# Layer 0's opening in a four-layer kernel: transfers reordered and split, two PSUM banks more, x turned ahead of ctx

## The chip, the cores and the metric

The kernel runs on all 8 cores of one Trainium2 chip; each core works on its own four sequences, and nothing is exchanged. A time is the device time of one execution in microseconds, that of the slowest core. TensorE does the matrix products, VectorE (DVE) and ScalarE (ACT) the elementwise work, GpSimd (POOL) some of it too, and SyncE (SP) issues most transfers.

## The reference

Four layers on x of 32 sequences x 64 tokens x 256, with a second input `ctx` of the same shape. Only layer 0 is touched by the change in its arithmetic's place, the others by the order of their steps.

```python
def _L0_xattn_ref(x, state, ...):                  # RWKV-like; state is ctx
    xn = _ln(x, ln1_w, ln1_b)
    sx = _token_shift(xn, state[:, i1])
    xxx = tanh((xn + sx * maa_x) @ maa_w1).reshape(b, l, 5, 1, 32)
    xxx = matmul(xxx, maa_w2).reshape(b, l, 5, E)
    x5 = xn[:, :, None] + sx[:, :, None] * (maa_stack + xxx)
    w = exp(-exp(time_decay + tanh(x5[:, :, 1] @ decay_w1) @ decay_w2))
    r, k, v = x5[:, :, 3] @ Wr.T, x5[:, :, 0] @ Wk.T, x5[:, :, 2] @ Wv.T
    g = silu(x5[:, :, 4] @ Wg.T)
    def step(s, rkvw):                             # over 64 tokens, a state of 8 x 8 for each of 32 heads
        a = k_t[..., None] * v_t[..., None, :]
        out = einsum('bhk,bhkd->bhd', r_t, u * a + s)
        return (a + w_t[..., None] * s, out)
    ...                                            # group norm, gate, Wo, then a small FFN
x = _L0(x, ctx); x = _L1(x, ctx)                   # attention of 16 heads of 16 over ctx
x = _L2(x, ctx)                                    # attention over channels, 1x1 convolutions
x = _L3(x, ctx, ctx)                               # two cross attentions of 16 heads x 128, and an FFN of 1024
```

## The kernel before

Each core holds 4 sequences, 256 tokens, as two tiles of 128 tokens or, turned, as two halves of 128 channels. Each engine's program is woven by hand from parts: part a is layer 0's opening, r its scan, s its tail, e what layers 1 and 2 need of ctx, b layer 1, c layer 2, l, q, p, v and o layer 3, k the keys and values of layer 3 (16 pairs of heads, all of ctx alone, so they are work that can stand anywhere), and on GpSimd and ScalarE w and x the splitting of weights into a high and a low part. A part is a list of steps, and the table `TAKE` holds one string for each engine: the letter at a place says which part does its next step there. An engine runs its steps in that order and stops at each wait, so a step behind a waiting one waits too.

Layer 0's opening (part a) runs so. SyncE loads x, ctx, the first constants, the weights of kv pair 0, the low-rank weights (`in_lora`), the other constants, kv pair 1, the eight 256x256 weights of layer 0 in one transfer (`in_sq`, 2 MB), then the states; GpSimd loads `spread` (512 KB, the matrices by which a value of a head is spread over its rows) before anything else. TensorE turns ctx and x (step names "ctx", "x"; lines of 429), ScalarE writes ctxT and xs, VectorE makes z. "lora in" (z by maa_w1, 4 products, shown as 8 records) goes to bank A0, ScalarE takes its tanh, and five "lora out i" (2 products each) go to banks A1, R0, R1, A0, A1. VectorE and GpSimd make five mixes of them ("mixp i", "mix i"). Then "decay in" (bank A0), "k" (A1), "v" (R1), "decay out" (A0), "r" (A1), "g" (A0), which wait for the reader of the bank as well as for their mix. Between them stand steps of part k: "keys m h" is 2 products (4 records, `ps<-ctxT,kv_ring`), "values m h" too (`ps<-kv_ring,ctxT`); and "fold values", two small products of constants.

The scan (part r) goes over d = 0 to 7. For each d TensorE makes "spread d" (two products of 128x512, `ps<-v_hi,spread` and `ps<-v_lo,spread`), VectorE multiplies it by k ("kv d", L1221) and scans over the tokens ("scan d", L1229), GpSimd multiplies the result by r ("read d", L1489), and TensorE sums over heads ("collect 0" and "collect 1", four reads each, `ps<-first_area,consts_sb` on 32 columns). scan d also waits for read d - 2, spread d for kv d - 1. VectorE adds the bias to a pair's values in "values m" (L1355).

## Time and profile before

| | |
|---|---|
| median of 3 runs | 245.25 us (244.2 to 247.46) |
| the profiled execution's own time | 245.11 us |
| its span on the slowest core, core 4 | 243.3 us |
| spans of the eight cores | 236.7 to 243.3 us |
| TensorE busy | 214.4 us, 88% of the span |
| VectorE, ScalarE, GpSimd busy | 53%, 48%, 43% |
| moved by DMA on one core | 29.96 MB |

A record in the timelines is one pass of a product; an fp32 product of 128x128 by 256 columns is two. Rows of one kind are merged, "x8" is their count, and the bracket at the end holds the engine's idle time before the row and what ended it. Starts are in us from the span's start. Such a row can overlap the next by 0.1 to 0.2 us, since the ends of products are modelled.

### The profile page before, as it was taken

How to read it: one execution, taken by the hardware profiler on the slowest of the kernel's cores; microseconds unless marked ns; L12 is line 12 of the kernel's file. 1: busy time of each engine (PE TensorE's matmuls, PEld its weight loads, DVE VectorE, ACT ScalarE, POOL GpSimd, SP SyncE). 2: the span in 40 equal slices, each digit the busy share in tenths (PEclk: the TensorE clock that was granted, in tenths of full speed). 3: DMA queues.
4: the chain of work that ended last, by engine and by line, in shares of the span. 5: the costliest groups of instructions: out<-in, count | busy, mean ns of one | idle time of the engine just before them, and what ended most of it. 6: DMA issues, size and time to landing. Idle time of an engine off the chain costs nothing.

```text
span 243.3 us, 5412 instructions; the slowest of 8 cores (236.7 to 243.3 us)
## 1 busy us (share of the span) xinstructions
PE 214.4 (88%) x2125; PEld 180.8 (74%) x2125; DVE 130.1 (53%) x273; ACT 116.3 (48%) x256; POOL 104.8 (43%) x102
## 2 busy tenths in 40 slices
PE   0579999788999998989867999999988999989695
PEld 0426778455877788877757899989978898878694
DVE  2115658984564399355563446876434558745401
ACT  2300164314241408546825567677376776671730
POOL 5001605481111556635674375245766563235400
PEclk9999999999999999999996899999999999999999
DMA  6997741202266565644262222223724222225001
GB/s 137 293 352 197 203 131 36 97 2 66 107 123 125 156 164 155 197 148 129 100 205 87 86 89 89 89 103 117 222 92 168 86 89 89 89 89 174 3 0 43
DMA packets 10697, 29.96 MB, mean 123 GB/s; under 512 B 2352, under 2 KB 3248, under 8 KB 10416
## 3 DMA queue, kind: packets, MB, share of 16 engines
q1 hardware_dynamic: 10528, 29.09, 40.6%
q0 software_dynamic: 144, 0.52, 0.8%
q8 instruction: 17, 0.28, 0.5%
q14 instruction: 8, 0.07, 0.1%
HBM read 29.35 MB, written 0.26 MB: 122 GB/s over the span
## 4 chain that ended last, share of the span: by engine, by line
PE 54%; DVE 16%; DMA 7%; ACT 7%; issue 6%; POOL 5%; DVEq 4%; SPq 1%; ACTq 0%; POOLq 0%
PE ps L424 50%; DMA first_area<-in_lora 5%; DVE first_area L1229 4%; POOL w_lo L1523 3%; DMA raw<-in_qow 2%; DVEq L1224 2%; PE ps L853 2%; DVE second_area L1167 1%; POOL rs L1455 1%; PE ps L429 1%; ACT w_hi L1130 1%; ACT probs L1044 1%; SPq L369 1%; ACT spread L1117 1%; PE ps L638 1%
## 5 line engine op out<-in xcount | busy, mean ns | idle before, releaser
L1523 POOL TENSOR_TENSOR w_lo<-raw,w_hi 128x512 fp32r<-128x512 f32 x54 | 69.1, 1297 | 52.1 <-ACT w_hi L1130 52.1
L1130 ACT CAST w_hi<-raw 128x512 fp32r<-128x512 f32 x54 | 32.3, 623 | 10.7 <-DMA raw<-in_qow 3.6
L424 PE MATMUL ps<-first_area 128*128 128x256 f32 (+4 forms) x100 | 24.5, 444 | 2.4 <-DMA first_area<-in_lora 1.3
L1516 POOL TENSOR_TENSOR vb<-vrow 128x256 f32<-128x256 f32 x16 | 11.7, 729 | 29.7 <-DVE v L1355 16.5
L424 PEld LDWEIGHTS ps<-first_area 128*128 128x128 f32 (+4 forms) x100 | 16.5, 206 | 9.7 <-issue 2.1
L1444 DVE SCALAR_TENSOR_TENSOR c_lo<-ps,consts_sb,spread 128x256 fp32r<-128x256 f32 x32 | 14.0, 478 | 9.7 <-ACT spread L1117 9.7
L1097 ACT ACTIVATE second_area<-ps,consts_sb 128x256 f32<-128x256 f32 x32 | 13.4, 470 | 8.2 <-PE ps L424 8.2
L424 PE MATMUL ps<-v_hi,w_hi 128*128 128x256 f32 x80 | 14.9, 310 | 1.9 <-ACT v_hi L1066 1.7
L1117 ACT ACTIVATE spread<-ps,consts_sb 128x256 fp32r<-128x256 f32 x32 | 13.4, 470 | 6.4 <-PE ps L424 6.4
L424 PE MATMUL ps<-ctxT,kv_ring 128*128 128x256 f32 x56 | 16.1, 424 | 0.3 <-DMA kv_ring<-in_kvw 0.3
L1489 POOL TENSOR_TENSOR first_area<-first_area 128x512 f32<-128x512 f32 x8 | 10.1, 1270 | 12.8 <-ACT first_area L942 7.5
L429 PE MATMUL ps<-consts_sb,second_area 128*128 128x128 f32 x24 | 4.3, 309 | 12.3 <-DMA consts_sb<-in_consts 8.5
L424 PE MATMUL ps<-kv_ring,ctxT 128*128 128x256 f32 x56 | 14.9, 395 | 0.0
L1058 ACT COPY kT<-ps 128x512 f32<-128x512 f32 x16 | 9.4, 584 | 11.5 <-PE ps L424 11.5
L1376 DVE TENSOR_REDUCE r<-ps 128x4 f32<-128x260 f32 x16 | 6.8, 423 | 14.0 <-PE ps L424 14.0
L1355 DVE TENSOR_TENSOR v<-ps,vb 128x512 f32<-128x512 f32 x16 | 10.9, 683 | 5.9 <-PE ps L424 5.9
L424 PE MATMUL ps<-v_hi,w_lo 128*128 128x256 f32 x80 | 13.2, 289 | 0.4 <-POOL w_lo L1523 0.4
L424 PEld LDWEIGHTS ps<-v_hi,w_hi 128*128 128x128 f32 x80 | 11.2, 196 | 3.2 <-ACT v_hi L1066 1.3
L424 PE MATMUL ps<-v_lo,w_hi 128*128 128x256 f32 x80 | 13.2, 288 | 0.4 <-DVE v_lo L1383 0.4
L424 PEld LDWEIGHTS ps<-ctxT,kv_ring 128*128 128x128 f32 x56 | 11.1, 209 | 3.2 <-issue 1.0
L429 PEld LDWEIGHTS ps<-consts_sb,second_area 128*128 128x128 f32 x24 | 2.9, 153 | 13.3 <-DMA consts_sb<-in_consts 8.5
L424 PEld LDWEIGHTS ps<-kv_ring,ctxT 128*128 128x128 f32 x56 | 10.7, 197 | 2.6 <-issue 0.9
(175 smaller groups left out, 465.6 us busy)
## 6 DMA issues: line engine op xcount, KB each, us to landing
raw<-in_qow SPq DMA_DIRECT2D x16, 512.0 KB, 3.6
raw<-in_kvw SPq DMA_DIRECT2D x9, 512.0 KB, 4.9
vrow<-in_vrows SPq DMA_DIRECT2D x16, 256.0 KB, 4.1
kv_ring<-in_kvw SPq DMA_DIRECT2D x7, 512.0 KB, 4.2
first_area<-in_sq SPq DMA_DIRECT2D x1, 2048.0 KB, 19.3
raw<-in_fc SPq DMA_DIRECT2D x4, 512.0 KB, 3.5
second_area<-in_sq SPq DMA_DIRECT2D x1, 1024.0 KB, 10.4
consts_sb<-in_consts SPq DMA_DIRECT2D x1, 834.0 KB, 13.7
```

Of the source, the lines that this page charges most:

```text
L424: return pe.matmul(out, lhsT, rhs, start=start, stop=stop, **kw)
L429: last = pe.transpose(chan(bank)[:, c, j * P:(j + 1) * P], src[:, j, c * P:(c + 1) * P], eye)
L1058: act.copy(kT3[:, 2 * m:2 * m + 2, :, 0:L].rearrange("p hd b l -> p (hd b) l"), ps[:, KB, :].rearrange("p (n l) -> p n l", l=L)).then_inc( ...
L1097: last = act.activation(qT[:, m % 2, hd], chan(QB)[:, hd], ACT.Identity, bias=of_head("bq", m, hd))
L1117: last = act.activation(c_hi[:, m % 2, hd].rearrange("p (t q) -> p t q", t=J), mixed_values[:, :, hd, :], ACT.Identity, bias=of_head("bias ...
L1130: act.copy(w_hi[half][:, n % SPLIT_RING], raw_half(n, half)).then_inc(s[f"hi_made_{half}"], 1)
L1229: ve.tensor_tensor_scan(sc[:, d % 2].rearrange("p c t -> p (c t)"), wsh.rearrange("p c b l -> p (c b l)"), ps[:, PRODUCTS, :], 0.0, ALU.mu ...
L1355: ve.tensor_tensor(v3[:, :, 2 * m:2 * m + 2, :].rearrange("p h hd x -> p h (hd x)"), tok(VB3), vb[:, m % 2:m % 2 + 1, :].broadcast_to([P, ...
L1444: last = ve.scalar_tensor_tensor(lo, mixed_values[:, :, hd, :], col[:, at:at + 1], hi.bitcast(F32), ALU.add, ALU.subtract)
L1489: gp.tensor_tensor(pr[:, d % Q], rT, sc[:, d % 2], ALU.mult).then_inc(GR.sem, GR.one(f"read {d}"))
L1516: gp.tensor_tensor(vb[:, m % 2, :], vrow[:, 0, :], vrow[:, 1, :], ALU.subtract).then_inc(s["vb_made"], 1)
L1523: gp.tensor_tensor(w_lo[half][:, n % SPLIT_RING], raw_half(n, half), w_hi[half][:, n % SPLIT_RING].bitcast(F32), ALU.subtract)\
```

## The change

It does these things:

- SyncE's first transfers stand in another order: x, first constants, ctx, `in_lora`, kv pair 0, then of layer 0's weights Wk and Wv, then Wr, the states, kv pair 1, the other constants, and the other five weights. They have semaphores of their own (`wkv_in`, `wr_in`, `wa_in`). The sum of the bytes is the same.
- GpSimd issues the transfer of `spread` in a step of its own ("d") behind mix 0, when `in_lora` has landed.
- "x" is turned ahead of "ctx", and ScalarE writes xs ahead of ctxT.
- "lora out 4" goes to bank B0 instead of A1, "decay in" and "decay out" to B1 instead of A0, exp(decay) to `bon` instead of `sx`. Waits for mixp 0, mixp 4 and for "decay e" move from these steps to g (mixp 3), to the turn of cn in part e (mixp 4) and to "fold values" (decay e).
- "k" stands ahead of "decay in".
- All strings of `TAKE` but the counts of their letters are new.

```diff
 TAKE = {
     "tensor":
-        "aakaaaakkaakaiaaaakrekrarerkrkrkrrkrerrkskseskksekkkskkkssskkbkbkbkkkbkkkkkkkkkbkbkbkbbbkbkkkkkkckkc"
+        "aakakaaakaaaaaaaerkikrrekrkkrarrrkrkerrkskskkskkskkekskekssskkbkbkbkkbkkbkkkkkkkbkkbkbbbkbkkkkkkkckk"
...
-        LORA_OUT = (A1, R0, R1, A0, A1)
+        LORA_OUT = (A1, R0, R1, A0, B0)
...
             load(x_in, (xres[:], xt))
+            load(cols_in, (consts_sb[:, :FIRST_CONSTS], consts[:, :FIRST_CONSTS]))
             load(c_in, (cin, ct))
-            load(cols_in, (consts_sb[:, :FIRST_CONSTS], consts[:, :FIRST_CONSTS]))
+            load(lora_in, (lora_sb, lora))
             load_kv(0)
-            load(lora_in, (lora_sb, lora))
+            load(wkv_in, (wsq_a[:, 1:3], sq[:, 1:3]))
+            load(wr_in, (wsq_a[:, 0:1], sq[:, 0:1]))
+            load(s0_in, *((s0[:, c], s0_dram[:, c]) for c in HALVES))
+            load_kv(1)
             load(rest_in, (consts_sb[:, FIRST_CONSTS:], consts[:, FIRST_CONSTS:]))
-            load_kv(1)
-            load(wa_in, (wsq_a, sq[:, 0:SQ_A]))
-            load(s0_in, *((s0[:, c], s0_dram[:, c]) for c in HALVES))
+            load(wa_in, (wsq_a[:, 3:], sq[:, 3:SQ_A]))
...
+                yield "k"
+                pe.wait_ge(wkv_in, 16)
+                pe.wait_ge(*mixed_at(MK))
+                to_channels(A1, W["Wk"], mix[:, MK]).then_inc(PA.sem, PA.one("k"))
                 yield "decay in"
-                pe.wait_ge(VA.sem, VA.at("mixp 3"))
                 pe.wait_ge(*mixed_at(MW))
                 for c in HALVES:
-                    last = mm(ps[0:DLORA, A0, 0:T], dw1[:, c, :], mix[:, MW, c, :], c == 0, c == 1)
+                    last = mm(ps[0:DLORA, B1, 0:T], dw1[:, c, :], mix[:, MW, c, :], c == 0, c == 1)
                 last.then_inc(PA.sem, PA.one("decay in"))
-                yield "k"
-                pe.wait_ge(wa_in, 16)
-                pe.wait_ge(*mixed_at(MK))
-                pe.wait_ge(VA.sem, VA.at("mixp 4"))
-                to_channels(A1, W["Wk"], mix[:, MK]).then_inc(PA.sem, PA.one("k"))
...
                 yield "g"
+                pe.wait_ge(wa_in, 16)
+                pe.wait_ge(VA.sem, VA.at("mixp 3"))
                 pe.wait_ge(*mixed_at(MG))
-                pe.wait_ge(AA.sem, AA.at("decay e"))
                 to_channels(A0, W["Wg"], mix[:, MG]).then_inc(PA.sem, PA.one("g"))
...
                 yield "fold values"
                 pe.wait_ge(cols_in, 16)
                 pe.wait_ge(rest_in, 16)
+                pe.wait_ge(AA.sem, AA.at("decay e"))
...
+            def part_d():
+                yield "spread"
+                gp.wait_ge(lora_in, 16)
+                gp.dma_start(spread[:], spread_rows).then_inc(spread_in, 16)
...
-            gp.dma_start(spread[:], spread_rows).then_inc(spread_in, 16)
```

TensorE, from the program's start to spread 0 (here `128x128 x4` are the turns, `ps<-ctxT,kv_ring` keys, `ps<-kv_ring,ctxT` values, `32x256` the second part of lora in, `64x256` decay in, `consts_sb` alone the fold, and all other rows of `ps<-first_area` the low-rank and 256x256 products). Before:

```order
L429 MATMUL ps<-consts_sb,second_area 128x128 x4
L429 MATMUL ps<-consts_sb,first_area 128x128 x4
L424 MATMUL ps<-ctxT,kv_ring 128x256 x2
L424 MATMUL ps<-first_area 128x256 x2
L424 MATMUL ps<-first_area 32x256 x2
L424 MATMUL ps<-first_area 128x256 x6
L424 MATMUL ps<-ctxT,kv_ring 128x256 x2
L424 MATMUL ps<-kv_ring,ctxT 128x256 x2
L424 MATMUL ps<-first_area 128x256 x4
L424 MATMUL ps<-kv_ring,ctxT 128x256 x2
L424 MATMUL ps<-first_area 64x256 x2
L424 MATMUL ps<-consts_sb 128x128
```

and now:

```order
L431 MATMUL ps<-consts_sb,first_area 128x128 x4
L431 MATMUL ps<-consts_sb,second_area 128x128 x4
L426 MATMUL ps<-ctxT,kv_ring 128x256 x2
L426 MATMUL ps<-first_area 128x256 x2
L426 MATMUL ps<-first_area 32x256 x2
L426 MATMUL ps<-ctxT,kv_ring 128x256 x2
L426 MATMUL ps<-first_area 128x256 x6
L426 MATMUL ps<-kv_ring,ctxT 128x256 x2
L426 MATMUL ps<-first_area 128x256 x8
L426 MATMUL ps<-first_area 64x256 x2
L426 MATMUL ps<-first_area 128x256 x10
L431 MATMUL ps<-consts_sb,second_area 128x128 x4
```

x's turn stands ahead of ctx's, keys 0 1 moved from behind lora out 2 to ahead of lora out 0, k from behind decay in to ahead of it, and values 0 1 and the fold moved out of the stretch.

TensorE, from the last projection to spread 2. Before:

```order
L424 MATMUL ps<-first_area 128x256 x14
L424 MATMUL ps<-ctxT,kv_ring 128x256 x2
L424 MATMUL ps<-v_hi,spread 128x512
L424 MATMUL ps<-v_lo,spread 128x512
L429 MATMUL ps<-consts_sb,second_area 128x128 x4
L424 MATMUL ps<-ctxT,kv_ring 128x256 x2
L424 MATMUL ps<-v_hi,spread 128x512
L424 MATMUL ps<-v_lo,spread 128x512
```

and now:

```order
L426 MATMUL ps<-first_area 128x256 x10
L431 MATMUL ps<-consts_sb,second_area 128x128 x4
L426 MATMUL ps<-v_hi,spread 128x512
L426 MATMUL ps<-v_lo,spread 128x512
L426 MATMUL ps<-kv_ring,ctxT 128x256 x2
L426 MATMUL ps<-consts_sb 128x128
L426 MATMUL ps<-consts_sb 128x1
L426 MATMUL ps<-ctxT,kv_ring 128x256 x2
L426 MATMUL ps<-v_hi,spread 128x512
L426 MATMUL ps<-v_lo,spread 128x512
```

The turn of cn (128x128 x4) stands ahead of spread 0, and values 0 1, the fold and keys 1 0 between spread 0 and spread 1.

GpSimd, from the first reciprocal deviation to the second read (L1478/L1484 are mixes, L1489/L1495 reads, `masku` the mask). Before:

```order
L1538 DMA spread<-in_spread_rows 128x1024
L1455 ISA
L1455 TENSOR_TENSOR rs<-mv,minus_half 128x2
L1478 TENSOR_TENSOR first_area<-first_area 128x512 x3
L1509 TENSOR_TENSOR kT<-consts_sb 128x64 x2
L1455 TENSOR_TENSOR rs<-mv,minus_half 128x2
L1516 TENSOR_TENSOR vb<-vrow 128x256
L1489 TENSOR_TENSOR first_area<-first_area 128x512
L1516 TENSOR_TENSOR vb<-vrow 128x256
L1489 TENSOR_TENSOR first_area<-first_area 128x512 x6
```

and now:

```order
L1456 TENSOR_TENSOR rs<-mv,minus_half 128x2
L1515 TENSOR_TENSOR kT<-consts_sb 128x64 x2
L1484 TENSOR_TENSOR first_area<-first_area 128x512
L1461 DMA spread<-in_spread_rows 128x1024
L1456 TENSOR_TENSOR rs<-mv,minus_half 128x2
L1484 TENSOR_TENSOR first_area<-first_area 128x512 x2
L1522 TENSOR_TENSOR vb<-vrow 128x256
L1495 TENSOR_TENSOR first_area<-first_area 128x512 x2
L1502 TENSOR_SCALAR second_area<-masku 128x256
L1504 TENSOR_SCALAR second_area<-second_area 128x256
L1522 TENSOR_TENSOR vb<-vrow 128x256
```

The DMA of `spread` moved from the first place to behind mix 0, and the mask from behind the scans to between read 1 and read 2.

## Rows read from the trace of the kernel before

**Rows 1.** The page's slices of the span, 40 of 6.08 us, core 4: busy tenths and GB/s.

```profile
PE   0579999788999998989867999999988999989695
...
DMA  6997741202266565644262222223724222225001
GB/s 137 293 352 197 203 131 36 97 2 66 107 123 125 156 164 155 197 148 129 100 205 87 86 89 89 89 103 117 222 92 168 86 89 89 89 89 174 3 0 43
```

**Rows 2.** Span and mean granted clock by core.

```profile
core 2: 236.7 us, clock 0.993
core 3: 241.6 us, clock 0.979
core 4: 243.3 us, clock 0.986
...
core 6: 242.6 us, clock 0.986
```

**Rows 3.** Timeline of TensorE, core 4: start, us, engine, line, tiles, count, idle before.

```profile
8.50 1.12 PE L429 MATMUL ps<-consts_sb,second_area 128*128 128x128 f32 x4 [8.50 <-DMA consts_sb<-in_consts]
...
14.11 3.92 PE L424 MATMUL ps<-first_area 128*128 128x256 f32 x8 [1.26 <-DMA first_area<-in_lora]
18.76 2.10 PE L424 MATMUL ps<-first_area 32*128 32x256 f32 x12 [0.73 <-ACT first_area L918]
20.79 2.08 PE L424 MATMUL ps<-ctxT,kv_ring 128*128 128x256 f32 x4
...
34.30 1.03 PE L424 MATMUL ps<-ctxT,kv_ring 128*128 128x256 f32 x4
...
55.10 1.07 PE L424 MATMUL ps<-first_area,consts_sb 128*32 128x256 f32 x16 [1.08 <-POOL first_area L1489]
```

**Rows 4.** The same, core 6.

```profile
13.15 3.92 PE L424 MATMUL ps<-first_area 128*128 128x256 f32 x8 [0.77 <-DMA first_area<-in_lora]
17.80 1.16 PE L424 MATMUL ps<-first_area 32*128 32x256 f32 x12 [0.73 <-ACT first_area L918]
18.89 1.13 PE L424 MATMUL ps<-ctxT,kv_ring 128*128 128x256 f32 x4
...
21.88 1.13 PE L424 MATMUL ps<-kv_ring,ctxT 128*128 128x256 f32 x4
23.27 1.08 PE L424 MATMUL ps<-first_area 128*64 128x256 f32 x4 [0.26 <-DVE first_area L1193]
24.28 0.61 PE L424 MATMUL ps<-consts_sb 128*128 128x128 f32 x4
25.17 6.67 PE L424 MATMUL ps<-first_area 128*128 128x256 f32 x28 [0.29 <-DVE first_area L1193]
31.68 1.03 PE L424 MATMUL ps<-ctxT,kv_ring 128*128 128x256 f32 x4
```

**Rows 5.** The same, core 3.

```profile
14.75 2.08 PE L424 MATMUL ps<-first_area 128*128 128x256 f32 x8 [0.85 <-DVE first_area L1172]
...
31.43 1.03 PE L424 MATMUL ps<-ctxT,kv_ring 128*128 128x256 f32 x4
```

**Rows 6.** The same, core 2.

```profile
29.84 1.03 PE L424 MATMUL ps<-ctxT,kv_ring 128*128 128x256 f32 x4
```

**Rows 7.** DMA issues, core 4: tiles, engine, count, KB, us from issue to landing.

```profile
first_area<-in_lora SPq DMA_DIRECT2D x1, 608.0 KB, 11.4
spread<-in_spread_rows POOLq DMA_DIRECT2D x1, 512.0 KB, 13.2
```

**Rows 8.** Timeline of VectorE, core 4.

```profile
32.75 0.68 DVE L1355 TENSOR_TENSOR v<-ps,vb 128x512 f32<-128x512 f32 x1
...
36.95 1.22 DVE L1229 TENSOR_TENSOR_SCAN first_area<-first_area,ps 128x512 f32<-128x512 f32 x1
...
39.11 1.22 DVE L1229 TENSOR_TENSOR_SCAN first_area<-first_area,ps 128x512 f32<-128x512 f32 x1
```

**Rows 9.** Stretch, us; busy us (records) of PE, PEld, DVE, ACT, POOL; clock, DMA; core 4.

```profile
80.00:126.00 46.00, 42.65 (x401) 36.65 (x399) 26.36 (x48) 25.01 (x51) 27.36 (x27) 1.00 0.52 152
```

More of the change, by code:

```diff
@@ L299, in program @@
         mixed_values = ps[:, CB:CB + 2, 0:T].rearrange("p t (hd q) -> p t hd q", hd=2)
-        x_in, c_in, cols_in, rest_in, lora_in, wa_in, s0_in, spread_in, mask_in, wb_in, brow_in = (sem(n + "_loaded") for n in (
-            "x", "ctx", "first_constants", "other_constants", "lora", "weights_a", "states", "spread", "mask", "weights_b", "rows"))
+        x_in, c_in, cols_in, rest_in, lora_in, wkv_in, wr_in, wa_in, s0_in, spread_in, mask_in, wb_in, brow_in = (sem(n + "_loaded") for n in (
+            "x", "ctx", "first_constants", "other_constants", "lora", "weights_k_v", "weights_r", "weights_a", "states", "spread", "mask", "weights_b", "rows"))
         kv_in = [sem(f"kv_weights_loaded_{i}") for i in range(KV_RING)]
@@ L316, in program @@
         DVE_ADDS = (1, 3)
-        PA = Steps(sem("tensor_a_steps"), ["ctx", "x", "lora in"] + [f"lora out {i}" for i in range(MIX)]
-                   + ["decay in", "k", "v", "decay out", "r", "g"])
-        AA = Steps(sem("scalar_a_steps"), ["ctxT", "xs", "th", "dl", "kT", "v hi", "decay e", "wsh", "rT", "vT", "gate tanh"])
+        PA = Steps(sem("tensor_a_steps"), ["x", "ctx", "lora in"] + [f"lora out {i}" for i in range(MIX)]
+                   + ["k", "decay in", "v", "decay out", "r", "g"])
+        AA = Steps(sem("scalar_a_steps"), ["xs", "ctxT", "th", "kT", "dl", "v hi", "decay e", "wsh", "rT", "vT", "gate tanh"])
         VA = Steps(sem("vector_a_steps"), ["xn", "z"]
@@ L490, in part_a @@
                 for m in HALVES:
[L491 removed]
+                    last = mm(chan(B1)[:, m, :], dw2[:, m * P:(m + 1) * P], dl)
                 last.then_inc(PA.sem, PA.one("decay out"))
                 yield "r"
+                pe.wait_ge(wr_in, 16)
                 pe.wait_ge(*mixed_at(MR))
@@ L905, in part_a @@
             def part_a():
+                yield "xs"
+                act.wait_ge(PA.sem, PA.at("x"))
+                affine_turned(xs, A1, "ln1_w", "ln1_b")
+                act.wait_ge(PA.sem, PA.at("ctx"))
+                act.copy(xs[:, :, :, 0:1], seq2(chan(A0))[:, :, :, 1:2]).then_inc(AA.sem, AA.one("xs"))
                 yield "ctxT"
-                act.wait_ge(PA.sem, PA.at("ctx"))
-                act.copy(xs[:, :, :, 0:1], seq2(chan(A0))[:, :, :, 1:2])
                 for c in HALVES:
@@ L918, in part_a @@
                 act.activation(th[0:LORA, 1, :], ps[0:LORA, A0, T:], ACT.Tanh).then_inc(AA.sem, AA.one("th"))
-                yield "dl"
-                act.wait_ge(PA.sem, PA.at("decay in"))
-                act.activation(dl, ps[0:DLORA, A0, 0:T], ACT.Tanh).then_inc(AA.sem, AA.one("dl"))
                 yield "kT"
@@ L924, in part_a @@
                 act.copy(kT, chan(A1)).then_inc(AA.sem, AA.one("kT"))
+                yield "dl"
+                act.wait_ge(PA.sem, PA.at("decay in"))
+                act.activation(dl, ps[0:DLORA, B1, 0:T], ACT.Tanh).then_inc(AA.sem, AA.one("dl"))
                 yield "v hi"
```

38 lines of the change are left out of this document (16 added, 22 removed).

## The prediction

> **What bounds the kernel now.** I read the page's slices first [rows 1]: TensorE is busy nine tenths from the fourth slice on, and the holes are in the first 12 us, while the DMA engines are full (digits 6, 9, 9). So the opening is a matter of what has landed, and after it TensorE's own order. The profiled execution took 245.11 us, 1.8 more than core 4's span of 243.3; the median of the runs shown is 245.25, so a span is turned into a time by adding 1.8. A measurement of this kernel can tell about 2% from no change.
>
> Next the cores side by side [rows 2]. They run one program, and their spans differ by 6.6 us. The timelines of TensorE [rows 3 to 6] show why. Call L the start of the products "lora out 0" (12 records, 32x256), and R the end of layer 0's projections, which is the start of "keys 1 0" behind the row of 28. R is 34.30 on core 4, 31.68 on core 6, 31.43 on core 3, 29.84 on core 2. Span less R is 209.0, 210.9, 210.2 and 206.9: what comes after R takes the same on all within 4 us, so an opening that is shorter shows in the span nearly one for one. Here lies the term that decides.
>
> What sets R: on core 4 the rows before 14.11 wait for DMAs, last for in_lora, which landed 11.4 us after its issue [rows 3, 7]. "Lora in" then takes 3.92 us for 8 records, on core 3 the same row takes 2.08 [rows 5]: I read this as the lower of TensorE's two clock levels, 1.2 GHz, on core 4 and the upper, 2.4, on core 3, by the twofold duration of the same eight records. Core 4 stays at the lower clock until about 22.9 (the keys, four records from 20.79, 2.08 against 1.13 on core 6), which is why its L to R is 15.54 and core 6's 13.88 [rows 3, 4].
>
> **The change part by part.**
>
> *Landings.* In the new order in_lora stands ahead of kv pair 0 on SyncE's queue, and TensorE still has "keys 0 0" ahead of "lora in". So "lora in" no longer waits for in_lora but for kv pair 0 and the 2.1 us of keys at the low clock. Ahead of kv 0's end stand 256 + 160 + 256 + 608 + 512 = 1792 KB, exactly what stood ahead of in_lora's end before. What is gone is the competitor: GpSimd's transfer of "spread", 512 KB, which was in flight for the first 13.2 us after its issue ahead of everything GpSimd does for layer 0 [rows 7]. Call K the landing of kv 0. Upper bound: no later than in_lora now, 14.1 on core 4. Lower bound: if nothing runs ahead of it, 1.83 MB at the rates of the slices (0.83 MB in the first 6.1 us, then 293 GB/s) are in at 9.5 [rows 1]. I take 2.0 less than in_lora now, near the middle: 12.0 on core 4; 11.1 on core 6, whose lora in began behind in_lora at 13.15 [rows 4]; 11.8 on core 3, where in_lora was in by 13.9 at the latest (14.75 less the 0.85 of waiting for VectorE [rows 5]).
>
> *x ahead of ctx.* x's turn needs the first constants, which landed at 8.5 on core 4 and stand second in the queue now, not third. The two turns took 2.0, and between them and lora in at 14.1, which waited for its DMA, ScalarE's and VectorE's steps had 3.6 at most [rows 3]. With x first they can start 1.0 sooner: 8.5 + 1.1 + 3.6 = 13.2 at the latest, before K + 2.1 = 14.1. So the turn of the order is hidden behind kv 0; with K at 9.5 the two would meet.
>
> *From K to L.* Keys 0 0 2.1, lora in 3.9 (low clock, as on core 4; bound 2.1), then "keys 0 1" is put ahead of lora out 0: 1.0 at the high clock, 2.1 at the low one, of which the tanh hid 0.73 before as idle time. I take the high clock from there. L = K + 7.0: core 6 18.1 (now 17.80), core 3 18.8 (17.56), core 4 19.0 (18.76). So up to here nothing is won; it is lost 0.2 to 1.3.
>
> *From L to R.* On core 6 this is 13.88 [rows 4]. Out of it go keys 0 1 (1.13), values 0 1 (1.13), the fold (0.61) and the two waits of 0.26 and 0.29 on VectorE, which the own banks for the last rank (B0) and the decay (B1) and the order k, decay, v end; 3.4, less 0.2 by which rows overlap: 10.7 is left. k needs mix 0 about 2.5 after L (one VectorE step, one of GpSimd) and comes at 3.1; its weights, split off, land 512 KB behind kv 0, long before. R = L + 10.7: core 6 28.8 (-2.9), core 3 29.5 (-1.9), core 4 29.7 (-4.6, since its low clock until 22.9 goes too).
>
> *The scan stage.* The moved 2.7 us (values 0 1, fold, keys 1 0) come back between spread 0 and spread 1, and g behind spread 4. One period of kv and scan is 2.16 (the scans start at 36.95 and 39.11 [rows 8]); TensorE has about 1.4 free in each. Walking the new order through: spread 1, 4 and 5 come 0.15 to 0.25 late, and VectorE has "values 0" (0.68 [rows 8]) between scan 1 and kv 2 where it stood ahead of the scans in idle time. The steps for kv, values and the weights done by collect 1 are the same set before and after. I make it +0.7 (bounds 0 and +3: if each filler in turn holds the next spread). The mask on GpSimd now stands between read 1 and read 2; scan 4 waits for read 2 only, so up to one period of it is covered.
>
> *Spread.* Its DMA is now issued behind mix 0, about L + 2.5, 21.3 on core 3, and spread 0 needs it by R + 1.1, 30.6. It has 9.3 us. Alone, 512 KB at the 352 GB/s of slice three is 1.5 us; in its old company it took 13.2 [rows 7], which would be 34.5. The queue empties about 30 (slices four to six, at 197 to 131 GB/s, are not full), so I take 0.4 late; bounds 0 and +3.9. Nothing passes it: TensorE takes its queue in order, and every filler stands behind spread 0.
> The Trainium skill, "DMA: Bandwidth & Descriptors", section on queues, rings and completion order, has each DMA engine take turns between the queues it has work for, packet by packet. By that spread would get half of the bandwidth, land in about 3 us, and this term would be 0. The row speaks against a fair share (512 KB in 13.2 us is 40 GB/s out of about 300), so I keep the 0.4.
>
> *Afterwards.* Up to x2 the fillers are shifted: one "values" half more stands ahead of x2 (values 5 0), 0.4 of it on the path, its work saved later: -0.6. In the attention of layer 1 TensorE idles 3.35 of 46 us [rows 9]; there "turn 0" now stands behind the first third of pair 7 instead of behind all of it, with exp 0 ahead of keys 7 on ScalarE. I take -0.6 of the 3.35 (bounds 0 and -1.5).
>
> *Sum.* +0.7 + 0.4 - 0.6 - 0.6 = -0.1, the same on all cores. Spans: core 6 242.6 - 2.9 - 0.1 = 239.6; core 3 241.6 - 2.0 = 239.6; core 4 243.3 - 4.7 = 238.6. The slowest, 239.6, plus 1.8: **241.4 us**, 1.6% below now.
>
> **The rivals.**
>
> *A: the landings and the clock are better than taken.* K at 9.5 makes lora in start at 11.6 instead of 13.2 to 13.9 (-1.6 to -2.3), and lora in at the high clock saves 1.9 more. For it: without the gap before lora in TensorE runs on from keys 0 0, and core 3 had the high clock there already [rows 5]. Against: core 4 ran it at the low clock after just as much work. One of the two gives 239.6, both 237.7; I put it at 239.0.
> By the Trainium skill, "TensorE: Matmul & The Clock Gate", part 1, the array is throttled by default and sustained work releases it. Keys, lora in and keys again without a gap would by that rule bring the clock up inside lora in, which is this rival's second half.
>
> *B: the gain is given back in the scans.* TensorE is full from slice four on [rows 1]; 2.7 us of fillers plus g come into a stage where each spread has only 1.4 us of room. If they cost their length in the chain (+3 instead of +0.7), 243.7; with the later orders bringing nothing, 244.5. Against: walked through step by step, the room of eight periods holds them.
>
> *C: slower than before.* Spread lands as slowly as it did, 34.5, and TensorE stands 3.9 at spread 0 with all fillers behind it. That takes back 3.5; where such a stop lets the clock fall, the rows that follow run at half speed as from 20.79 on core 4 (+1). 241.4 + 3.5 + 1.0 = 245.9. It decides from a landing of about 34.8 on core 3 without the clock. For it: its row; against: by then most of the queue is through.
>
> *D: the opening isn't what sets the span.* Then the time stays near 245. The four cores speak against it.
>
> **Chances.** Forecast 0.47, A 0.25, B 0.17, C 0.08, D 0.03. Range 238.6 to 245.2: it leaves out the better half of A and C. Below 240.35 (over 2% faster) lie most of A and a little of the forecast, 0.25; above 250.2 only a C with a fallen clock all along, 0.03; within 0.72.
>
> **What would show it.** TensorE's lora in starts at 13 to 14 behind kv_ring, not behind in_lora; L is no earlier than now; R is 28.8 to 29.7 on the slow cores; the time from R to collect 1 (16 records, 128x256 on 32 columns, behind read 7) grows from 20.8, which is 55.10 less 34.30 on core 4 [rows 3], to about 21.5; spread 0 waits for its DMA under 1 us; span less R stays 206 to 211. I am wrong if lora in starts before 12 (A), if a row v_hi,spread waits for in_spread_rows for some us (C), or if span less R grows by over 2 (B).

## The result, and the profile after

The changed kernel took 248.75 us (median of four runs, 248.26 to 250.09), the kernel before beside it 245.64. The ratio is 1.013, 95% interval 1.009 to 1.018. Measured again at the end (e11 below) the ratio was 1.009 (1.005 to 1.013). So it is about 1% slower where I had forecast 1.6% faster, and lies outside my range.

The profiled execution took 249.18 us; its slowest core is core 6. Of the page, the slices (40 of 6.18 us, busy tenths, then the granted clock in tenths and what the DMA engines did):

```profile
PE   0399878989999999997859899999999999988795
...
PEclk9999979999999999999795999999999999999799
DMA  4999841503745457474522222316625222234001
GB/s 115 293 259 230 255 75 67 110 17 104 163 67 178 141 117 208 122 122 131 209 87 85 85 87 87 87 30 185 191 111 172 87 85 87 89 96 160 4 0 42
```

Two places are new: slice six (31 to 37 us), with PE at 7 and the clock at 7, and slices 19 and 20 (111 to 124 us), with PE at 7 and 8 and the clock at 7 in the second of them. PE in [rows 1] has its 8 and 9 at both. The first is the stop at spread, the second the one in layer 2. The hole in slices 21 and 22 isn't new: [rows 1] has its 6 and 7 there. The cores, to be laid beside [rows 2]:

```profile
core 2: 242.0 us, clock 0.986
core 3: 246.5 us, clock 0.965
core 4: 240.7 us, clock 0.986
...
core 6: 247.4 us, clock 0.966
```

Core 4 gained 2.6 us, core 6 lost 4.8, core 3 4.9. TensorE on core 6 (start, us, engine, line, tiles, count, idle before), which answers to [rows 4]:

```profile
11.93 2.07 PE L426 MATMUL ps<-ctxT,kv_ring 128*128 128x256 f32 x4 [2.60 <-DMA kv_ring<-in_kvw]
13.80 3.37 PE L426 MATMUL ps<-first_area 128*128 128x256 f32 x8
17.09 1.13 PE L426 MATMUL ps<-ctxT,kv_ring 128*128 128x256 f32 x4
18.15 1.15 PE L426 MATMUL ps<-first_area 32*128 32x256 f32 x12
...
29.31 0.60 PE L431 MATMUL ps<-consts_sb,second_area 128*128 128x128 f32 x4
32.72 0.50 PE L426 MATMUL ps<-v_hi,spread 128*128 128x512 f32 x1 [2.81 <-DMA spread<-in_spread_rows]
33.06 0.39 PE L426 MATMUL ps<-v_lo,spread 128*128 128x512 f32 x1
33.29 1.50 PE L426 MATMUL ps<-kv_ring,ctxT 128*128 128x256 f32 x4
34.59 0.85 PE L426 MATMUL ps<-consts_sb 128*128 128x128 f32 x4
35.30 2.00 PE L426 MATMUL ps<-ctxT,kv_ring 128*128 128x256 f32 x4
```

The opening is as forecast: lora in behind kv_ring and not behind in_lora, L at 18.15, R (now the 0.60 us row) at 29.31. Then TensorE stands 2.81 us for spread, and the rows behind it run at up to twice their length (2.00 for four records that take 1.03 at full clock [rows 3]). The granted clock of core 6 is 0.84 from 31 to 35 us, 0.74 from 35 to 39 and 1.00 again from 39 to 43; core 4, which waits 1.78 us, keeps 1.00 throughout.

The other loss is at 110 to 118 us, in layer 2, where the softmax of p2 is scaled. VectorE, GpSimd and TensorE of core 4, after:

```profile
110.76 3.61 DVE L1345 TENSOR_SCALAR probs<-probs,red 128x256 f32<-128x256 f32 x4
114.29 0.16 DVE L1341 RECIPROCAL red<-red 128x4 f32<-128x4 f32 x1
114.53 1.14 DVE L1345 TENSOR_SCALAR probs<-probs,red 128x256 f32<-128x256 f32 x4
...
110.67 0.74 POOL L1522 TENSOR_TENSOR vb<-vrow 128x256 f32<-128x256 f32 x1 [1.33 <-DVE v L1356]
111.37 1.32 POOL L1529 TENSOR_TENSOR w_lo<-raw,w_hi 128x512 fp32r<-128x512 f32 x1
112.88 1.34 POOL L1529 TENSOR_TENSOR w_lo<-raw,w_hi 128x512 fp32r<-128x512 f32 x1 [0.19 <-ACT w_hi L1131]
...
114.42 3.39 PE L687 MATMUL ps<-consts_sb,probs 128*128 128x128 f32 x16 [2.28 <-DVE probs L1345]
```

The same in the kernel before, where p2's first four instructions met an idle GpSimd:

```profile
114.75 1.14 DVE L1344 TENSOR_SCALAR probs<-probs,red 128x256 f32<-128x256 f32 x4
...
108.65 0.74 POOL L1516 TENSOR_TENSOR vb<-vrow 128x256 f32<-128x256 f32 x1 [1.51 <-DVE v L1355]
109.35 3.74 POOL L1523 TENSOR_TENSOR w_lo<-raw,w_hi 128x512 fp32r<-128x512 f32 x3
116.64 0.73 POOL L1516 TENSOR_TENSOR vb<-vrow 128x256 f32<-128x256 f32 x1 [3.55 <-DVE v L1355]
```

The first group of four takes 3.61 us while GpSimd works beside it and the second 1.14 when GpSimd has stopped. The first four take 0.79, 1.365, 0.34 and 1.35 us one by one: GpSimd has three instructions there, each holds up one of VectorE's until it ends, and the 0.34 us one falls into GpSimd's gap of 0.19. All eight cores show it. TensorE stops 2.27 to 2.29 us for these four, and on all eight cores its granted clock over 112 to 122 us is 0.83 to 0.85: the 16 records take 3.39 us here, where the kernel before has 1.09 us for each eight.

VectorE and GpSimd meet in the same way where layer 3's first input is normalised, and this they do in both kernels on all eight cores. The kernel before, core 4:

```profile
125.81 2.61 DVE L1167 TENSOR_SCALAR second_area<-xres,mv,rs 128x256 f32<-128x256 f32 x2 [0.80 <-POOL rs L1455]
125.73 2.53 POOL L1523 TENSOR_TENSOR w_lo<-raw,w_hi 128x512 fp32r<-128x512 f32 x2
128.47 0.66 PE L429 MATMUL ps<-consts_sb,second_area 128*128 128x128 f32 x4 [2.67 <-DVE second_area L1167]
```

The same two instructions take 0.73 us later in the kernel, with GpSimd idle. This meeting explains nothing of the difference, but it is a cost of the same kind that neither kernel avoids; no run moves it.

For every kernel I took the same marks from the eight timelines and averaged them over the cores of its profiled execution, in us (the eight cores of one profile differ by some 3 us in L and by up to 4.5 in layer 3 on). L is the start of lora out 0; "scans" is from the first to the last start of the eight scans; "layer 2" is from the statistics of x3 to those of layer 3's first input; the last column is the mean span, the one ahead of it the median time's ratio to before.

| kernel | L | L to scan 0 | scans | scan 7 to x3 | layer 2 | layer 3 on | ratio | span |
|---|---|---|---|---|---|---|---|---|
| before | 17.39 | 16.90 | 15.55 | 52.33 | 18.68 | 119.51 | 1 | 240.4 |
| after | 18.05 | 15.24 | 17.23 | 52.45 | 20.62 | 120.01 | 1.013 | 243.6 |
| e1 | 19.30 | 13.82 | 16.14 | 52.69 | 20.44 | 120.29 | 1.001 | 242.7 |
| e2 | 17.78 | 14.89 | 16.99 | 52.40 | 17.71 | 120.01 | 0.997 | 239.8 |
| e3 | 17.71 | 15.95 | 17.59 | 52.50 | 18.66 | 119.47 | 1.004 | 241.9 |
| e4 | 19.31 | 13.80 | 16.14 | 52.42 | 17.81 | 120.12 | 0.987 | 239.6 |
| e5 | 16.65 | 17.06 | 15.56 | 52.79 | 17.92 | 120.06 | 0.995 | 240.0 |
| e6 | 17.46 | 13.83 | 16.13 | 52.58 | 18.00 | 119.96 | 0.983 | 238.0 |
| e7 | 17.46 | 13.80 | 16.86 | 52.43 | 18.20 | 119.44 | 0.987 | 238.2 |
| e8 | 17.31 | 15.20 | 16.15 | 52.50 | 17.75 | 119.93 | 0.984 | 238.8 |
| e9 | 17.56 | 13.80 | 16.14 | 52.44 | 18.67 | 119.68 | 0.989 | 238.3 |
| e10 | 17.31 | 13.85 | 16.13 | 52.50 | 20.40 | 120.45 | 0.996 | 240.6 |
| e11 | 17.54 | 15.08 | 17.22 | 52.41 | 20.65 | 120.60 | 1.009 | 243.5 |

From before to after the mean span grows by 3.2: L +0.7, L to scan 0 -1.7, scans +1.7, layer 2 +1.9, the rest +0.6.

### The profile page after: what moved, and what is told of

Same layout as the page of the kernel before. It is cut to its first block, busy times and chain, and to the rows that moved or that the text cites. A ratio compares the mean times of both kernels' runs of the same rounds, so it can differ in the third digit from the quotient of the medians.

```text
span 247.4 us, 5412 instructions; the slowest of 8 cores (240.7 to 247.4 us)
## 1 busy us (share of the span) xinstructions
PE 215.6 (87%) x2125; PEld 183.6 (74%) x2125; DVE 129.9 (52%) x273; ACT 117.0 (47%) x256; POOL 105.3 (43%) x102
## 4 chain that ended last, share of the span: by engine, by line
PE 57%; DVE 15%; DMA 8%; issue 6%; POOL 6%; ACT 4%; DVEq 2%; SPq 1%; POOLq 0%; ACTq 0%
PE ps L426 53%; DMA spread<-in_spread_rows 5%; DMA kv_ring<-in_kvw 4%; POOL first_area L1495 2%; DVE probs L1345 2%; DVE second_area L1168 2%; POOL w_lo L1529 2%; PE ps L855 1%; PE ps L431 1%; POOL rs L1456 1%; DVE c_lo L1445 1%; DVE second_area L1379 1%; ACT second_area L1072 1%; DVE st L1157 1%; DVE r L1430 1%
## 5 line engine op out<-in xcount | busy, mean ns | idle before, releaser
L426 PE MATMUL ps<-first_area 128*128 128x256 f32 (+4 forms) x100 | 23.0, 406 | 0.2 <-POOL first_area L1484 0.2
L1495 POOL TENSOR_TENSOR first_area<-first_area 128x512 f32<-128x512 f32 x8 | 10.1, 1273 | 12.5 <-DVE first_area L1230 10.9
L426 PEld LDWEIGHTS ps<-v_hi,w_hi 128*128 128x128 f32 x80 | 11.8, 207 | 2.0 <-ACT v_hi L1067 1.3
L426 PEld LDWEIGHTS ps<-v_lo,w_hi 128*128 128x128 f32 x80 | 11.4, 199 | 0.8 <-DVE v_lo L1384 0.6
L426 PE MATMUL ps<-second_area,v 64*64 64x64 f32 x512 | 11.1, 224 | 0.9 <-DVE c_lo L1445 0.8
```

What stands on the lines that cost most here:

```text
L426: return pe.matmul(out, lhsT, rhs, start=start, stop=stop, **kw)
L1495: gp.tensor_tensor(pr[:, d % Q], rT, sc[:, d % 2], ALU.mult).then_inc(GR.sem, GR.one(f"read {d}"))
```

## The experiments

**e1: spread issued first again.**

```diff
             def part_d():
                 yield "spread"
-                gp.wait_ge(lora_in, 16)
-                gp.dma_start(spread[:], spread_rows).then_inc(spread_in, 16)
...
+            gp.dma_start(spread[:], spread_rows).then_inc(spread_in, 16)
             weave("gpsimd", ...
```

> The changed kernel with one thing undone: the transfer of spread is issued again as GpSimd's first act, everything else stays. Theory (late spread): in the changed kernel TensorE waits 1.0 to 2.8 us for spread at spread 0, and where the wait is 2.3 us or more (cores 1, 3 and 6) its clock falls and the scans take 18.26 us in place of 16.6. So here the wait at spread 0 is under 0.3 us, scan 0 to scan 7 is 16.6 us on all eight cores, and the whole is 1.3 to 2.5 us shorter on the slowest core, less up to 0.7 us if kv 0 lands later for it: 246.2 to 248.1, likeliest 247.2. Rival (order): the scan stage is longer because of the rows woven between the scans, and the wait only stands where TensorE would wait for scan 0 anyhow; then cores 1, 3 and 6 keep about 18.3 us and the whole stays at 248.3 to 249. Layer 2's stage (stats of x3 to the start of layer 3) stays at 20.5 to 20.9 in both.

Measured: 245.99 us, ratio 1.001 (0.998 to 1.004), just under the range expected. No core waits for spread, and the scans take 16.14 us on all eight, none 18.3: the late transfer was the cause, not the order. The price stands in the L column, 1.25 us later than after. On core 6:

```profile
12.54 2.08 PE L426 MATMUL ps<-ctxT,kv_ring 128*128 128x256 f32 x4 [3.98 <-DMA kv_ring<-in_kvw]
...
30.96 0.48 PE L426 MATMUL ps<-v_hi,spread 128*128 128x512 f32 x1
```

kv 0 is waited for 3.98 us in place of 2.60. So the early spread takes from kv 0 what it took from in_lora before. The gain of e1 isn't at scan 0 (33.1 us in e1, 33.3 after) but in the scans.

Layer 2 was left as it was here, and its cores part. VectorE's p2 0 takes 3.62 us and TensorE stops for it for 2.27 us on core 1 and 2.28 on core 3. The engines' busy time over the same ten microseconds, with the granted clock in the third column from the end as in [rows 9], is on core 1 and then on core 3:

```profile
113.00:123.00 10.00, 8.61 (x56) 7.42 (x56) 4.42 (x13) 4.86 (x8) 3.61 (x5) 0.83 0.45 136
...
113.00:123.00 10.00, 6.88 (x56) 5.54 (x55) 6.23 (x13) 4.95 (x10) 5.16 (x5) 1.00 0.41 134
```

Layer 2 takes 20.57 us on core 1 and 19.66 on core 3. Four cores of e1 and two of e10 keep the clock behind this stop, all six at 19.65 to 19.69. So the price of the collision has two parts, the stop itself and the fall of the clock behind it.

**e2: GpSimd keeps off while p2 is scaled.**

```diff
                     gp.wait_ge(s[f"hi_made_{half}"], n + 1)
+                    if n == 5 and half == 1:
+                        gp.wait_ge(VC.sem, VC.at("p2 1"))
```

> The changed kernel with one wait more: GpSimd holds its low part 5 of the second half until VectorE has finished p2 1, so that GpSimd computes nothing while VectorE scales the four quarters of p2 0 and of p2 1. Theory (collision): the four TENSOR_SCALAR of p2 0 take 3.6 us because GpSimd's TENSOR_TENSOR on w_lo run at the same time and only one of the two gets at the memory; without them they take 1.1 to 1.2 us, TensorE's wait ahead of turn2 0 falls from 2.3 to under 0.8 us, the clock doesn't fall there, the stage from the stats of x3 to the start of layer 3 takes 18.5 to 19.2 us in place of 20.5 to 20.9, and the whole is 1.6 to 2.2 us shorter, 246.5 to 247.1. If the late low parts hold up TensorE later, 0.5 us of it comes back. Rival (TensorE's order): turn2 0 and turn2 1 stand back to back and TensorE has nothing to lay between, so it waits whatever VectorE does: the stage stays over 20 us and the whole at 248.3 to 249.3.

Measured: 245.16 us, ratio 0.997 (0.993 to 1.000), more than 1% below the changed kernel. TensorE's order is untouched, so the rival falls: the wait went with the collision. VectorE, GpSimd and TensorE on core 0:

```profile
111.53 1.58 DVE L1345 TENSOR_SCALAR probs<-probs,red 128x256 f32<-128x256 f32 x4
...
113.36 1.14 DVE L1345 TENSOR_SCALAR probs<-probs,red 128x256 f32<-128x256 f32 x4
...
111.45 0.73 POOL L1522 TENSOR_TENSOR vb<-vrow 128x256 f32<-128x256 f32 x1 [1.34 <-DVE v L1356]
114.64 5.17 POOL L1531 TENSOR_TENSOR w_lo<-raw,w_hi 128x512 fp32r<-128x512 f32 x4 [2.46 <-DVE probs L1345]
...
113.17 1.09 PE L687 MATMUL ps<-consts_sb,probs 128*128 128x128 f32 x8 [0.24 <-DVE probs L1345]
```

The vb that is left beside p2 0 still costs 0.44 us (1.58 against 1.14). I had sized the gain too small, since I expected layer 2 to go back to the 18.7 us of before; it went to 17.71. So the new order is itself worth about 1.0 us in layer 2 (against e3 below; e3 has no such wait, and its p2 1 meets one vb, 1.47 us in place of 1.14), and the collision costs 2.9: 2.0 by the stop (19.66 where e1 keeps its clock, 17.70 here) and 0.9 or more by the clock behind it. From layer 3 on the new order is 0.5 us longer in the table (120.01 against 119.47), which is within the scatter of the cores.

**e3: before's order from x3 on.** The tables of all four engines are the changed kernel's up to x3 and those of before behind it; of TensorE's, where "mn" (c) goes back ahead of the keys of pair 10:

```diff
-        "...kbkkkkkkkckk"  "cckkkkkkkkcckckkkkkl..."
+        "...kbkkkkkkckkc"  "kkckkkkckkckkkckkkkk..."
```

> The changed kernel up to x3, and from there on (layer 2's normalised tokens, layers 2 to 4) the order of before on all four engines. Theory (collision): GpSimd's low parts then stand beside p2 as they did before, the four TENSOR_SCALAR take 1.1 us, the stage to layer 3 is 18.5 to 19.0 us, the stages after it lose their 0.5 us too, and the whole is 246.0 to 246.8. If it comes out 0.5 us or more below the run with the added wait, the rest of the reweaving costs that much by itself; if above it, the reweaving was worth that much. Rival: the loss in layer 2 comes from the raw weights or the transfers arriving otherwise than before, not from the order; then the stage stays over 20 us and the whole at 248 to 249.

Measured: 247.54 us, ratio 1.004 (1.000 to 1.008), above the range. Layer 2 is at 18.66, as expected, without any wait added: the order decides whether the collision comes about. The rest of the miss is spread again. In the profile four cores waited 2.3 to 4.3 us for it (scans 18.1 to 18.95).

**e4: both e1 and e2.**

> Both edits of the first two runs together: spread issued first, and low part 5 of the second half held until p2 1. If the two causes are separate and add, the whole is 2.9 to 4.2 us below the changed kernel, 244.5 to 245.8, likeliest 245.3, no slower than the kernel before. If the second cause only shows because the first shifted the work against the transfers, the sum is less than its parts: over 246.

Measured: 243.16 us, ratio 0.987 (0.983 to 0.991), below the range expected. The two causes are separate and add: the table has 16.14 in the scans and 17.81 in layer 2. It is faster than either kernel.

**e5: the opening and the scans of before, with e4's tail.** The kernel before, its transfers and banks included, with the changed kernel's tables from x3 on and e2's wait.

> The kernel before up to x3 (its transfers, banks and orders), then the changed kernel's order from x3 on, with GpSimd's low part 5 held until p2 1 as in e2. It prices the change's opening and scans: the rest is that of e4. Theory: the changed order behind x3 is worth about 1 us by itself once the collision is gone (stats of x3 to the start of layer 3: 17.7 us in e2, 18.7 us in before), so this kernel is 1.0 to 2.2 us faster than before, ratio 0.991 to 0.996, likeliest 0.993, and slower than e4 (0.987) by what the opening with an early spread is worth, 0.5 to 1.8 us. Rival: the changed opening is worth nothing even with spread early, as layer 1 and 2 take up what it gives; then this one lies within 0.3 us of e4 (ratio 0.987).

Measured: 244.23 us, ratio 0.995 (0.991 to 0.999). Scan 0 starts at 33.7 us here and at 33.1 in e4, 31.3 in e6. So the later orders are worth about 0.5%, and the opening with a timely spread about 1% on top (e6 against e5, 0.983 and 0.995, whose intervals don't meet).

**e6: spread in between.** Issued by GpSimd ahead of mix 0 and behind kv 0's landing, at 11.6 us on core 4 where the changed kernel has 20.4; e2's wait stays.

```diff
                 yield "spread"
-                gp.wait_ge(lora_in, 16)
+                gp.wait_ge(kv_in[0], 16)
...
-        "akadeaakrrek..."     (gpsimd: rs 0, extra keys, mix 0, spread)
+        "akdaeaakrrek..."     (rs 0, extra keys, spread, mix 0)
```

> The run e2 (changed kernel, low part 5 held) with spread issued by GpSimd after its first steps, behind a wait for kv 0's landing, and ahead of mix 0: at about 12 us in place of 21. Theory: issued first, spread takes bandwidth from kv 0 and lora in starts 1.3 us later (19.3 against 18.05 us, mean of the cores); issued at 21 it lands after TensorE wants it. Issued at 12 it does neither: lora in starts at 18.0 to 18.3, no core waits over 0.3 us at spread 0, scan 0 starts 1.0 to 1.3 us earlier than in e1 and e4 (mean 33.1 there, 31.8 to 32.1 here), scan 0 to scan 7 takes 16.15 us on all cores, and the ratio to before is 0.981 to 0.986, likeliest 0.983 (241.9 us where before is at 246.1). Rival: something else is late by then (the weights of k, v and r, which share the queues with it), TensorE waits for those instead and the ratio stays at 0.987 or above.

Measured: 241.94 us, ratio 0.983 (0.978 to 0.988), the fastest of all. TensorE on core 6 starts kv 0's keys as in the changed kernel and finds spread there:

```profile
11.86 2.08 PE L426 MATMUL ps<-ctxT,kv_ring 128*128 128x256 f32 x4 [2.63 <-DMA kv_ring<-in_kvw]
...
29.56 0.60 PE L431 MATMUL ps<-consts_sb,second_area 128*128 128x128 f32 x4
29.91 0.47 PE L426 MATMUL ps<-v_hi,spread 128*128 128x512 f32 x1
```

Scan 0 starts 3.0 us earlier than before (mean 31.3 against 34.3; against e5, which has the same opening as before, it is 2.4). That is what the opening was worth, and the changed kernel kept 1.0 of it. L came earlier than I expected, 17.46 against 18.0 to 18.3.

**e7: spread late, but with an emptier queue.** On e2; spread is issued where the change puts it, and SyncE holds the 1 MB of weights, and with it the masks behind it, until spread has landed.

```diff
+            sp.wait_ge(spread_in, 16)
             load(wb_in, (wsq_b, sq[:, SQ_A:]))
```

> The run e2 with one wait more: SyncE issues the 1 MB of the second group of square weights only when spread has landed; spread is issued where the change puts it, at about 21 us. Theory (crowded queues): spread needs 11 us from issue to landing in the changed kernel because SyncE has put 1 MB of weights, a mask and the next kv rows ahead of it or beside it; without the 1 MB it lands 2 to 4 us sooner, TensorE's waits at spread 0 (1.0 to 2.8 us) fall under 0.5 us, scan 0 to scan 7 takes 16.2 to 16.6 us on every core, and the whole is 0.5 to 1.5 us faster than e2, ratio 0.991 to 0.996, if the weights still arrive in time. Rival (own cost): spread's 11 us are its own, by its packets or by GpSimd's way of issuing it, and the waits stay at 1 us and more with e2's ratio of 0.997 or worse.

Measured: 242.62 us, ratio 0.987 (0.982 to 0.992), better than expected. DMA issues of core 1, first 40 us (tiles, KB each, us to landing), of the changed kernel and of e7:

```profile
second_area<-in_sq SPq DMA_DIRECT2D x1, 1024.0 KB, 20.5
...
spread<-in_spread_rows POOLq DMA_DIRECT2D x1, 512.0 KB, 10.8
```

```profile
second_area<-in_sq SPq DMA_DIRECT2D x1, 1024.0 KB, 7.3
...
spread<-in_spread_rows POOLq DMA_DIRECT2D x1, 512.0 KB, 6.9
```

3.9 us sooner, for 1 MB less beside it (9.5 to 11.3 us on the eight cores of the changed kernel, 5.3 to 7.3 here); no core waits for spread. So some 4 of the 11 us came from what was in flight beside it. What sets the 5 to 7 that are left, against 1.5 for its bytes at the rate of slice three [rows 1], isn't shown. But on three cores what was held back is late in its turn, and the scans take 17.5 to 18.2 us. On core 1 TensorE waits 0.82 us for second_area<-in_sq and the clock falls; on cores 3 and 7 it waits 2.50 and 1.93 for GpSimd, which waited for the masks (they stand behind the 1 MB on SyncE, and GpSimd's mask step ahead of read 2).

**e8: values 0 where it was.** On e6, one step moved on TensorE and one on VectorE, shown by the start of their tables' strings.

```diff
-        tensor "aakakaaakaaaaaaaerki..."   (spread 0, values 0 1)
+        tensor "aakakaaakaaaaaaaekri..."   (values 0 1, spread 0)
-        vector "aaeaaaaaeaarrrrrkrr..."    (scan 1, values 0)
+        vector "aaeaaaaaeaakrrrrrrr..."    (values 0, ahead of ruk and the scans)
```

> The run e6 with two places swapped back to those of before: on TensorE values 0 1 stands ahead of spread 0, and on VectorE values 0 stands ahead of the scans in place of between scan 1 and scan 2. Theory: scan 0 to scan 7 takes 15.55 us in before and 16.15 with an early spread because VectorE's 0.68 us on values 0 lies between two scans; here it takes 15.4 to 15.7, scan 0 starts at most 0.3 us later than in e6 (VectorE and TensorE have idle time ahead of it), and the whole is 0.3 to 0.6 us faster than e6, a ratio lower by 0.001 to 0.003, hardly more than the measurement can tell. Rival: TensorE, and not VectorE, sets the pace there (its rows between the spreads are the same in number); then the stage stays at 16.0 to 16.2.

Measured: 241.97 us, ratio 0.984 (0.979 to 0.989), no different from e6. Half of my theory held: the scans take 15.6 us on the five cores whose clock stays, so the 0.68 us of values 0 was what stretched them. The other half fell: scan 0 starts 1.4 us after e6's in the column L to scan 0, where I had allowed 0.3. VectorE waits 2.97 us there for TensorE's values 0 (core 0), and the scans stand behind it. And on three cores the clock falls. TensorE on core 0, then on core 2:

```profile
34.65 0.50 PE L426 MATMUL ps<-v_hi,spread 128*128 128x512 f32 x1 [1.43 <-DVE ps L1222]
34.98 0.40 PE L426 MATMUL ps<-v_lo,spread 128*128 128x512 f32 x1
35.21 1.89 PE L426 MATMUL ps<-second_area 128*128 128x256 f32 x8
```

```profile
34.18 0.50 PE L426 MATMUL ps<-v_hi,spread 128*128 128x512 f32 x1 [1.43 <-DVE ps L1222]
34.51 0.40 PE L426 MATMUL ps<-v_lo,spread 128*128 128x512 f32 x1
34.75 3.27 PE L426 MATMUL ps<-second_area 128*128 128x256 f32 x8
```

The two idle times of TensorE ahead of these rows are the same, 0.64 or 0.65 and 1.43 us; one core runs on at 1.89, the other needs 3.27 for the same eight records.

**e9: p2's four instructions as one**, on e6 without the wait of e2.

```diff
-                    for n in range(4):
-                        part = p2[:, j, n * E:(n + 1) * E]
-                        last = ve.tensor_scalar(part, part, red2[:, 2, 4 * j + n:4 * j + n + 1], None, ALU.mult)
+                    part = p2[:, j, :].rearrange("p (n e) -> p n e", e=E)
+                    ve.tensor_tensor(part, part, red2[:, 2, at].unsqueeze(2).broadcast_to([P, 4, E]), ALU.mult)
```

> The changed kernel with spread issued behind kv 0's landing as in e6, without the hold on low part 5, and the four TENSOR_SCALAR that scale a half of p2 written as one TENSOR_TENSOR against the reciprocals spread out. GpSimd computes beside it as in the changed kernel. Theory (one engine at a time, whoever starts first): in the changed kernel each of the four short instructions can be caught behind an instruction of GpSimd, and three of the four are; one instruction can be caught once. So p2 0 takes 1.2 to 2.6 us in place of 3.6, the stage from the stats of x3 to the start of layer 3 takes 17.7 to 19.2 us in place of 20.6, and the ratio to before is 0.983 to 0.990, likeliest 0.986. Rival A (the form alone takes the memory from GpSimd; a TENSOR_TENSOR doesn't): p2 0 takes 1.2 us on every core and the stage 17.7. Rival B (they share by turns, in proportion): p2 0 takes 3 us or more again and the stage stays over 20 us.

Measured: 242.29 us, ratio 0.989 (0.985 to 0.993). VectorE and GpSimd on core 0:

```profile
109.81 1.74 DVE L1344 TENSOR_TENSOR probs<-probs,red 128x1024 f32<-128x1024 f32 x1
...
111.71 2.05 DVE L1344 TENSOR_TENSOR probs<-probs,red 128x1024 f32<-128x1024 f32 x1
...
110.42 4.47 POOL L1528 TENSOR_TENSOR w_lo<-raw,w_hi 128x512 fp32r<-128x512 f32 x2
```

p2 0 at 1.74 is within what I expected. GpSimd pays the larger part: 4.47 us, 2.26 for each of two instructions that take 1.28 alone. The rows fit the first of the three accounts, one engine at a time by who starts first. GpSimd's vb ends at 110.47 and p2 0 1.08 us behind it; GpSimd's first w_lo ends at 112.68 and p2 1 again 1.08 us behind it, and the two w_lo each end 1.13 us behind a p2. No run has this VectorE instruction undisturbed, so its own 1.08 us is an estimate from these rows. Since it is caught at most once, TensorE stops 0.39 and 1.12 us (2.27 in the changed kernel) and keeps its clock on all eight cores (1.09 us for eight records). Layer 2 comes to 18.67, against 20.40 in e10 and 18.00 in e6.

**e10: e6 without the wait on the low part.**

> The changed kernel with spread issued behind kv 0's landing as in e6, nothing else: e6 without the hold on low part 5. It is the partner of e6 and e9. Theory: the opening as in e6 (lora in at 17.5, scan 0 at 31.3 us, scans 16.15 us), and the collision as in the changed kernel: p2 0 at 3.6 us, the stage to layer 3 at 20.0 to 20.9 us (17.8 in e6), the whole 2.2 to 3.0 us slower than e6, ratio 0.993 to 0.997. Rival: the earlier opening moves VectorE and GpSimd against each other and the collision goes by itself; then the stage is under 19 us and the ratio near e6's 0.983.

Measured: 243.86 us, ratio 0.996 (0.993 to 0.998). p2 0 is at 3.6 us again on seven cores (2.63 on core 7) and layer 2 at 20.40. An opening that is early by 2 us moves VectorE and GpSimd together, so the collision stays. Its rival is out.

**e11: the changed kernel again.**

> The changed kernel itself once more, on the chip of e9 and e10, to have its ratio from more runs than the first time and its stages from a second profile. Expected: ratio 1.009 to 1.015; TensorE waits for spread at spread 0 on at least six cores, and on each core where that wait is over 2.2 us the scans take about 18.3 us, on the others 16.6; the stage from the stats of x3 to the start of layer 3 at 20.5 to 20.9 us on all eight.

Measured: 247.61 us, ratio 1.009 (1.005 to 1.013). Layer 2 is at 20.5 to 20.9 on all cores. All eight wait for spread, 0.92 to 2.73 us. The scans take 18.2 to 18.3 on the two cores with 2.28 and 2.73, and also on core 3 with 2.00, which I had not expected.

## Why the prediction was wrong

Two steps failed. The wait for spread, put at 0.4 us, was 1.0 to 2.8 and pulled the clock down on the three cores where it was longest. And the term for what comes behind x2 took VectorE's work in layer 2 as unchanged, where it met GpSimd's and made the layer 1.9 us longer. The opening itself was worth about what I had said.

*Landings, x ahead of ctx, K to L, L to R: right in kind.* kv 0 was in at 11.9 on core 6 (11.1 forecast), L came at 18.15, 17.66 and 17.19 on cores 6, 3 and 4 (18.1, 18.8, 19.0 forecast), L to R took 11.16 on all three (10.7), and R was 29.3, 28.8 and 28.35 (28.8, 29.5, 29.7). So L was 1.1 and 1.8 us earlier than forecast on cores 3 and 4 and L to R 0.5 longer on all three. The clock rose inside lora in (3.37 us for the eight records on core 6), the second half of rival A in part. Measured at scan 0 with spread out of the way, e6 has the opening at 3.0 us over the mean core, 2.4 against e5.

*Spread: the step that failed first.* I had put it 0.4 us late: 9.3 us from its issue to its use, and a landing after 9.7. Both terms were off the same way. It was issued 3.2 us behind L and not 2.5 (20.42 with L at 17.19 on core 4), and spread 0 stood 0.6 us behind R and not 1.1, so 8.5 us were left; and it took 9.5 to 11.3, 10.4 in the mean. TensorE waited 1.0 to 2.8 us, 1.9 in the mean, and L to scan 0 was 1.4 longer than in e6. Each term is half of the miss, and the landing is what made the long waits (11.3 on core 6). I argued from slices four to six of before that the queue would be half empty by 30 us, but the change also moves SyncE's later issues forward. The 1 MB of second_area on core 4, before and after:

```profile
20.72 0.43 SPq L369 DMA_DIRECT2D second_area<-in_sq  x1
...
11.50 0.67 SPq L369 DMA_DIRECT2D second_area<-in_sq  x1
```

So it and the masks were in flight with spread (18.7 us from issue to landing on core 4). The question that I left out was what else the reordering lets start sooner. e7 shows that these cost spread some 4 us. The landing in 3 us that I had worked out as an estimate from the Trainium skill ("DMA: Bandwidth & Descriptors", "Queues, rings and completion order") didn't come: the changed kernel has 9.5 to 11.3, and e7, with less beside it, 5.3 to 7.3.

*The clock behind the wait.* It belonged to rival C, with 0.08. On cores 1, 3 and 6 the stop of 2.3 to 2.8 us was followed by rows at half speed, and by 1.65 us more in the scans. That is 0.6 in the mean and all of it on the slowest core, which sets the time. Cores 0, 2, 4, 5 and 7 stopped for 0.98 to 2.12 us and kept it. Rival C was right in its mechanism; its time, 245.9, fell short mainly for the collision below.

*The scan stage.* Forecast +0.7 for the fillers, at most +3. It is +0.6 by the order (e6, e10 against before) and +0.45 more on every core where spread is late, as kv 1 is then late too. The term held for what it named; e8 shows which filler it was. (In rival B the last sum is off: 243.7 with 0.6 or 1.2 of the later orders given back is 244.3 or 244.9, not 244.5. Nothing hangs on it.)

*Afterwards: the larger miss.* Forecast -1.2, by the fillers up to x2 and the attention of layer 1. The orders themselves brought 1.0 us in layer 2 (e2 against e3), of which I had seen nothing there. The collision of VectorE and GpSimd took 2.9 (after against e2; 2.4 in e10 against e6), so layer 2 was 1.9 longer. Of the 2.9 the stop is 2.0, and 0.9 the clock that fell behind it on all eight cores. I walked the new order through for TensorE alone. The change moves p2 0 and GpSimd's low parts to the same time, which no wait in the program shows, and the price is in four instructions that I took for a constant 1.14 us. The stretch on which I had put the gain didn't move (52.33 and 52.45 from scan 7 to x3).

By the Trainium skill ("SBUF — State Buffer", section "Who interferes with whom"), VectorE in a mode that takes both ports and GpSimd exclude each other, and the one that issues second stands still until the first is done; TENSOR_SCALAR is among the instructions that can enter such a mode. The 1.365 us for a 0.34 us instruction, ending 0.2 us behind GpSimd's, agrees with that. A TENSOR_TENSOR with both inputs in SBUF contends with GpSimd's reads by the same section, and e9's rows agree that GpSimd is held up (4.47 us in place of 2.56).

*The sum.* The slowest core was to be at 239.6. It came to 247.4: its opening at scan 0 34.27 us (34.33 before, nothing won, as core 6 had the longest wait), its scans +2.7, layer 2 +1.9. Span less R was to stay at 206 to 211 and is 218.1. What would have shown it was named: a row v_hi,spread that waits some us for in_spread_rows.
